# Mixture-of-experts kernel: up and down products interleaved one by one instead of in runs

## The chip, the cores and the metric

The kernel runs on one NeuronCore of a Trainium2 chip. The metric is the device time of one execution in microseconds (us). Before the change it was 950.1 us, the median of three runs (949.52 to 954.05).

## The reference

The input x has 2048 rows of 256 numbers. A graph layer adds a term to it. Then comes one transformer block: attention, a layer norm, and a mixture of eight experts of which each row uses one. Cut to the part that the change touches:

```python
t = h.reshape(b * s, d)                                  # 2048 rows of 256
probs = jax.nn.softmax(t @ gate_W + gate_b, axis=-1)
idx, gw = jnp.argmax(probs, axis=-1), jnp.max(probs, axis=-1)
hid = jax.nn.gelu(jnp.einsum('nd,edf->enf', t, W1) + b1[:, None, :])       # up, to 1024
out_all = jnp.einsum('enf,efd->end', hid, W2) + b2[:, None, :]             # down, to 256
out = jnp.einsum('ne,end->nd', jax.nn.one_hot(idx, E), out_all) * gw[:, None]
```

The kernel computes only the expert that a row chose.

## The kernel before, in words

The program has four phases, each a block in which every engine has its own instruction stream. The phases project, attend, route and experts follow one another. The change lies in the last one, `phase_experts`, which starts near 790 us.

Routing sorts the 2048 rows by expert into 23 slots of 128 rows, so each slot has one expert. A slot is worked through as follows.

- GpSimd gathers the slot's 128 rows from DRAM into `tok`, five slots ahead (`gather`, L1202). When a slot's result is ready it writes it out (`scatter`, L1208). The gather for slot s+5 stands behind the scatter of slot s in GpSimd's stream.
- TensorE turns the rows (`turn_tokens`, L1228, two transposes into `ps_t`). ScalarE and VectorE split the turned rows into two float16 parts `th` and `tl` (L1285 and L1307).
- The up weights of all experts lie in SBUF already. SyncE copies those of the slot's expert, two times 512 KB, into one of two buffers `w1_b` (L1192). It does so for slot s+2 once the last up product of slot s is done. "Staged up weights" means these buffers.
- Up: 48 matmuls (`up`, L1233). The hidden layer has eight blocks `f` of 128. Each takes six matmuls of 128 moving columns: three products of split parts times two halves of the depth. Blocks 0 to 3 go to the PSUM bank `ps_h0` and 4 to 7 to `ps_h1`, and each bank is a "half".
- ScalarE applies gelu to a half (L1295, four instructions). It waits for that half's `up_done` and for the slot's bias `b1_b`, which VectorE copies (L1313).
- VectorE splits the hidden half into two float16 parts (L1322 and L1324).
- Down: 24 matmuls of 256 moving columns into `ps_y` (`down`, L1239). The down weights are read in place. VectorE adds the bias (L1330), then the residual (L1337).

TensorE works on two slots in one `step(s)`: the up products of slot s and the down products of slot s-2. In program order, a step is 24 up, two transposes for slot s+1, 12 down, 24 up, 12 down. Each half of a step begins with its waits, and the matmuls themselves carry none. The first half waits for the slot's weights, for `th` and `tl`, for a free `ps_h0`, for both hidden halves of slot s-2 and for a free `ps_y`. The second half waits for a free `ps_h1`. `up_done` is raised after the 24 up products of each half. Steps 0 and 1 have no down products, and steps 23 and 24 have no up products, so 21 steps have both.

VectorE's order within slot s is: copy the bias, split hidden half 0 of s, split the turned rows of s+1, output of slot s-2, split hidden half 1 of s. ScalarE's order is: gelu half 0 of s, `th` of s+1, gelu half 1 of s. At slots 0, 8 and 16 every engine that needs the experts' numbers also loads a packed register (`experts`).

Of the kernel before, what the change touches and what calls it, by code (L numbers as in the profile page):

```python
# [25 lines left out]
SLOTS = (N + E * (P - 1)) // P  # L26
# [1119 lines left out]
def phase_experts(nc, T, dr):  # L1146

    HALF = FC // 2
    AHEAD, KEPT = 5, 3
    with ExitStack() as ctx:  # L1150
# [27 lines left out]
        def experts(eng, s, pack):  # L1178

            if s % PACK == 0:  # L1180
                pack = eng.value_load(packed_e[0:1, s // PACK:s // PACK + 1], min_val=0, max_val=E ** PACK - 1)
            return pack, (pack // E ** (s % PACK)) % E

        @block.sync
        def _(sp):
            pack = None
            for s in range(SLOTS):
                pack, e = experts(sp, s, pack)
                if s >= 2:
                    sp.wait_ge(up_done, (s - 2) * 2 + 2)  # L1190
                for w in ("w1h", "w1l"):
                    sp.dma_start(w1_b[w][:, s % 2, :, :],  # L1192
                                 T[w][:, bass.ds(e, 1), :, :].rearrange("p a c f -> p (a c) f")).then_inc(w1_in[s % 2], 16)
# [27 lines left out]
        @block.tensor  # L1221
        def _(pe):
            def turn_tokens(s):
                pe.wait_ge(tok_in[s % AHEAD], 16 * (s // AHEAD + 1))
                if s:
                    pe.wait_ge(tl_ready, s)
                for kc in range(KC):
                    last = nc.tensor.transpose(ps_t[:, kc * P:(kc + 1) * P], tok[:, s % AHEAD, kc * P:(kc + 1) * P], ident[:, :])  # L1228
                last.then_inc(turned, 1)

            def up(s, f, kc, w, x):
                first, last = (w, kc) == ("w1h", 0) and x is th, (w, kc) == ("w1l", KC - 1)
                return nc.tensor.matmul(ps_h[f // HALF][:, (f % HALF) * P:(f % HALF + 1) * P],  # L1233
                                        w1_b[w][:, s % 2, kc, f * P:(f + 1) * P],
                                        x[:, s % 2, kc * P:(kc + 1) * P], start=first, stop=last)

            def down(s, e, n):
                f, (x, w) = n // 3, ((0, "w2h"), (1, "w2h"), (0, "w2l"))[n % 3]
                return nc.tensor.matmul(ps_y[s % 2][:, 0:D], hid16[x][:, s % KEPT, f * P:(f + 1) * P],  # L1239
                                        T[w][:, bass.ds(e, 1), f, :].rearrange("p a d -> p (a d)"),  # L1240
                                        start=n == 0, stop=n == 3 * FC - 1)

            UP = [(f, kc, w, x) for f in range(FC) for w, x in (("w1h", th), ("w1h", tl), ("w1l", th)) for kc in range(KC)]
            PER = len(UP) // (3 * FC)

            def step(s, old_e):
                for half in range(2):
                    if s < SLOTS:
                        if half == 0:
                            pe.wait_ge(w1_in[s % 2], 32 * (s // 2 + 1))  # L1250
                            pe.wait_ge(th_ready, s + 1)
                            pe.wait_ge(tl_ready, s + 1)
                        if s:
                            pe.wait_ge(gelu_done, s * 2 + half - 1)
                    if s >= 2 and half == 0:
                        pe.wait_ge(hid_split, (s - 2) * 2 + 2)
                        if s >= 4:
                            pe.wait_ge(y_ready, s - 3)
                    if s < SLOTS:
                        for f, kc, w, x in UP[half * PER * 3 * HALF:(half + 1) * PER * 3 * HALF]:  # L1260
                            last_up = up(s, f, kc, w, x)
                        last_up.then_inc(up_done, 1)
                    if s + 1 < SLOTS and half == 0:
                        turn_tokens(s + 1)
                    if s >= 2:
                        for n in range(half * 3 * HALF, (half + 1) * 3 * HALF):
                            last_down = down(s - 2, old_e, n)
                if s >= 2:
                    last_down.then_inc(down_done, 1)

            turn_tokens(0)
            pack, of_slot = None, []
            for s in range(SLOTS + 2):
                if s < SLOTS:
                    pack, e = experts(pe, s, pack)
                    of_slot.append(e)
                step(s, of_slot[s - 2] if s >= 2 else None)
# [143 lines left out]
```

## Time and profile before

| what | value |
|---|---|
| median of three runs | 950.1 us |
| the profiled execution's own time | 949.88 us |
| its span in the profile | 948.2 us |
| granted TensorE clock, mean of the span | 0.935 of full speed |
| TensorE matmul busy | 814.6 us, 86% |
| VectorE busy | 639.3 us, 67% |
| ScalarE busy | 439.5 us, 46% |
| GpSimd busy | 290.6 us, 31% |

The span is what the profiler recorded of that execution. The 1.7 us between it and the execution's own time lie around the recorded instructions. Busy time is the time in which an engine had at least one instruction in flight. Matmuls overlap in a pipeline, so a busy TensorE can still lose time between starts; distances between the starts of matmuls tell more.

### The profile page before, as it was taken

The numbers are of one execution on the slowest core, as the hardware profiler recorded it, in microseconds if no ns is written. First come the engines' busy times: TensorE is split into PE (matmuls) and PEld (weight loads), VectorE is DVE, ScalarE is ACT, GpSimd is POOL, SyncE is SP. The second block draws the span as 40 slices with busy tenths as digits, with TensorE's granted clock in tenths as the row PEclk, the third lists the DMA queues.
The fourth block names the chain that finished last, engine by engine and source line by source line (L and its number), as shares of the span: only waits on it lengthen the run. The fifth ranks groups of instructions, "written<-read, shape, count | busy, mean of one in ns | idle before, by whom it ended". The sixth has DMA issues, their size and how long they took to land. (4 is left out here: it accounts for less than half of the span.)

```text
span 948.2 us, 19023 instructions
## 1 busy us (share of the span) xinstructions
PE 814.6 (86%) x5787; PEld 340.1 (36%) x5787; DVE 639.3 (67%) x1258; ACT 439.5 (46%) x906; POOL 290.6 (31%) x211
## 2 busy tenths in 40 slices
PE   2577773999999999999999999999996773899996
PEld 1344430222222222222222222222222563899885
DVE  4769846877777777777777777777731673566553
ACT  1557660255555555555555555555562021444442
POOL 1012234042432423423324224233250422133332
PEclk9779995699999999999999999999998775999999
DMA  8458522211111111111111111111112524577660
GB/s 321 161 168 268 185 83 74 56 52 30 55 51 51 35 47 51 51 31 53 51 48 36 49 51 36 46 53 34 45 32 87 163 67 145 216 260 250 246 225 32
DMA packets 60445, 94.73 MB, mean 100 GB/s; under 512 B 11756, under 2 KB 47536, under 8 KB 58224
## 3 DMA queue, kind: packets, MB, share of 16 engines
q1 hardware_dynamic: 46704, 69.22, 21.7%
q10 hardware_dynamic: 10752, 16.78, 5.3%
q0 software_dynamic: 2944, 8.14, 3.0%
q8 instruction: 26, 0.43, 0.2%
q14 instruction: 19, 0.16, 0.1%
HBM read 55.24 MB, written 15.61 MB: 75 GB/s over the span
## 5 line engine op out<-in xcount | busy, mean ns | idle before, releaser
L747 DVE TENSOR_REDUCE max_part<-ps_m 128x1 f32<-128x512 f32 x512 | 331.7, 683 | 108.3 <-PE ps_m L623 106.6
L730 ACT ACTIVATE p_ring<-ps_e 128x512 f32<-128x512 f32 x512 | 281.4, 595 | 264.3 <-PE ps_e L677 264.3
L623 PE MATMUL ps_m<-k_st,q_st 96*128 (+1 forms) x512 | 202.9, 397 | 31.6 <-DVE max_part L747 16.8
L607 POOL TENSOR_SCALAR stage<-stage 128x1024 f32<-128x1024 f32 x32 | 88.7, 2771 | 356.9 <-DMA stage<-in_W 356.9
L677 PE MATMUL ps_e<-q_st,k_st 98*128 98x512 f16 x512 | 195.6, 386 | 0.0
L644 PE MATMUL ps_o<-p_ring,v_head 128*32 128x512 f32 x1024 | 136.4, 605 | 0.0
L653 PE MATMUL ps_d<-p_ring,ones_b 128*32 128x512 f32 x1024 | 136.4, 604 | 0.0
L677 PEld LDWEIGHTS ps_e<-q_st,k_st 98*128 (+1 forms) x512 | 48.9, 97 | 218.1 <-issue 100.4
L1295 ACT ACTIVATE hid<-ps_h,b_b 128x128 f32<-128x128 f32 x184 | 52.7, 370 | 71.7 <-DVE b_b L1313 49.7
L623 PEld LDWEIGHTS ps_m<-k_st,q_st 96*128 96x128 f16 x512 | 50.3, 98 | 90.1 <-DVE max_part L747 53.9
L1233 PE MATMUL ps_h<-th,w1h_b 128*128 128x128 f16 x368 | 51.5, 222 | 6.0 <-DVE tl L1307 3.1
L1208 POOL DMA_INDIRECT out<-out_b,to_row x23 | 25.3, 1098 | 95.4 <-DVE out_b L1337 93.8
L1233 PE MATMUL ps_h<-tl,w1h_b 128*128 128x128 f16 x368 | 51.6, 222 | 0.0
L1233 PE MATMUL ps_h<-th,w1l_b 128*128 128x128 f16 x368 | 51.6, 222 | 0.0
L1239 PE MATMUL ps_y<-w2h,hid_l 128*128 x184 | 50.2, 273 | 0.0
L1239 PE MATMUL ps_y<-w2h,hid_h 128*128 x184 | 50.2, 273 | 0.0
L1239 PE MATMUL ps_y<-w2l,hid_h 128*128 x184 | 50.2, 273 | 0.0
L1322 DVE TENSOR_SCALAR hid_h<-hid 128x512 f16<-128x512 f32 x46 | 19.5, 423 | 31.5 <-ACT hid L1295 30.2
L653 PEld LDWEIGHTS ps_d<-p_ring,ones_b 128*32 128x32 f32 x1024 | 20.2, 108 | 52.3 <-issue 52.3
L644 PEld LDWEIGHTS ps_o<-p_ring,v_head 128*32 128x32 f32 x1024 | 20.1, 108 | 48.2 <-issue 40.1
L769 DVE COPY d_raw<-ps_d 128x512 f32<-128x512 f32 x32 | 22.1, 691 | 22.3 <-PE ps_d L653 22.3
L288 DVE CUSTOM_DVE_ANT_0 junk_v<-adj_b,xn 128x2048 f32<-128x2048 int32 x16 | 36.6, 2285 | 0.0
(191 smaller groups left out, 992.2 us busy)
## 6 DMA issues: line engine op xcount, KB each, us to landing
adj_b<-in_adj SPq DMA_DIRECT2D x16, 1024.0 KB, 7.2
stage<-in_W ACTq DMA_DIRECT2D x32, 512.0 KB, 3.4
w1h_b<-w1h SPq DMA_DIRECT2D x23, 512.0 KB
w1l_b<-w1l SPq DMA_DIRECT2D x23, 512.0 KB
k_st<-kh_scratch SPq DMA_DIRECT2D x24, 128.0 KB, 2.4
q_st<-qh_scratch SPq DMA_DIRECT2D x96, 32.0 KB, 1.7
x_all<-in_x SPq DMA_DIRECT2D x4, 512.0 KB, 5.8
hx_scratch<-x_b SPq DMA_DIRECT2D x16, 128.0 KB, 4.0
```

The source lines that it names most:

```text
L288: nc.vector.tensor_tensor_reduce(out=junk_v[:, :], in0=adj_b[:, j, :], in1=xn0[:, :], scale=1.0, scalar=0.0, op0=ALU.mult, op1=ALU.add, ac ...
L607: nc.gpsimd.tensor_scalar(raw, raw, WS, None, ALU.mult).then_inc(w_step, 1)
L623: nc.tensor.matmul(ps_m[j % 2][:, :], q_st[0:QW, c, (j // NG) * P:(j // NG + 1) * P], k_st[0:QW, par, (j % NG) * GW:(j % NG + 1) * GW].rea ...
L644: m = nc.tensor.matmul(ps_o[i * HD:(i + 1) * HD, :], v_head[:, min(n % NG, 1), j, :], p_ring[:, j % PR, :], start=g == 0, stop=g == GROUPS ...
L653: m = nc.tensor.matmul(ps_d[i * HD:(i + 1) * HD, :], ones[:, :], p_ring[:, (KG * g + i) % PR, :], start=g == 0, stop=g == GROUPS - 1, skip ...
L677: nc.tensor.matmul(ps_e[j % 2][:, :], k_st[0:QM, par, j * P:(j + 1) * P].rearrange("p a k -> p (a k)"), q_st[0:QM, c, :], start=True, stop ...
L730: nc.scalar.activation(p_ring[:, j % PR, :], ps_e[j % 2][:, :], ACT.Exp, scale=SCALE / MS).then_inc(probs_ready, 1)
L747: nc.vector.tensor_reduce(max_part[:, i:i + 1], ps_m[i % 2][:, :], AX.X, ALU.max).then_inc(piece_max[i % 2], 1)
L1208: pool.indirect_dma_start(dr["out"], bass.IndirectOffsetOnAxis(ap=T["to_row"][:, s:s + 1], axis=0), out_b[:, s % 2, :], None, bounds_check ...
L1233: return nc.tensor.matmul(ps_h[f // HALF][:, (f % HALF) * P:(f % HALF + 1) * P], w1_b[w][:, s % 2, kc, f * P:(f + 1) * P], x[:, s % 2, kc ...
L1239: return nc.tensor.matmul(ps_y[s % 2][:, 0:D], hid16[x][:, s % KEPT, f * P:(f + 1) * P], T[w][:, bass.ds(e, 1), f, :].rearrange("p a d -> ...
L1295: last = nc.scalar.activation(hid[:, f, :], ps_h[half][:, (f % HALF) * P:(f % HALF + 1) * P], ACT.Gelu_apprx_tanh, bias=b1_b[:, s % 2, f:f ...
```

## The change

The order of the matmuls within a half of a step changes. Before, a half was 24 up products, then (in half 0) the two transposes for the next slot, then 12 down products. After, a half is twelve groups of two up products and one down product. The last up product's `up_done` and the transposes come behind all twelve groups. No instruction is added or removed, and the waits stand at the head of the half as before. `PER`, 2, is the number of up products for each down product.

```diff
+                    for n in range(half * 3 * HALF, (half + 1) * 3 * HALF):
+                        if s < SLOTS:
+                            for f, kc, w, x in UP[n * PER:(n + 1) * PER]:
+                                last_up = up(s, f, kc, w, x)
+                        if s >= 2:
+                            last_down = down(s - 2, old_e, n)
                     if s < SLOTS:
-                        for f, kc, w, x in UP[half * PER * 3 * HALF:(half + 1) * PER * 3 * HALF]:
-                            last_up = up(s, f, kc, w, x)
                         last_up.then_inc(up_done, 1)
                     if s + 1 < SLOTS and half == 0:
                         turn_tokens(s + 1)
-                    if s >= 2:
-                        for n in range(half * 3 * HALF, (half + 1) * 3 * HALF):
-                            last_down = down(s - 2, old_e, n)
```

## Rows read from the trace of the kernel before

**Rows 1.** Page, part 1: busy us (share of the span) and instructions.

```profile
PE 814.6 (86%) x5787; PEld 340.1 (36%) x5787; DVE 639.3 (67%) x1258; ACT 439.5 (46%) x906; POOL 290.6 (31%) x211
```

**Rows 2.** Windows: us, busy us (instructions) by engine; granted clock, DMA share, GB/s.

```profile
811.79:934.56 122.77, 117.79 (x1552) 109.90 (x1553) 71.65 (x165) 53.37 (x188) 39.75 (x38) 1.00 0.64 228
...
857.39:862.91 5.52, 5.52 (x76) 5.24 (x74) 3.47 (x8) 2.56 (x10) 2.09 (x2) 1.00 0.65 238
```

**Rows 3.** Waits of TensorE, 812 to 934: us in total, times, longest.

```profile
PE ps_t L1228 <- DMA tok<-hx_scratch,from_row: 3.4, 5, 1.7
...
PE ps_h L1233 <- issue: 0.9, 2, 0.5
PE ps_h L1233 <- DMA w1l_b<-w1l: 0.6, 2, 0.4
```

**Rows 4.** Timeline of TensorE, 820.19 to 822.84: start, us, engine, line.

```profile
820.19 0.28 PE L1233 MATMUL ps_h<-th,w1h_b 128*128 128x128 f16 x2
...
821.53 0.27 PE L1239 MATMUL ps_y<-w2h,hid_h 128*128 x1
...
822.84 0.28 PE L1233 MATMUL ps_h<-th,w1h_b 128*128 128x128 f16 x2
```

**Rows 5.** Tile ps_h: duration ns min/median/max, first and last start.

```profile
L1233 PEld LDWEIGHTS ps_h<-th,w1l_b x368: 97/98/147, 800.6 to 933.1; 128*128 128x128 f16 x184
```

**Rows 6.** Timeline of one step, 857.39 to 862.91.

```profile
859.84 1.14 ACT L1295 ACTIVATE hid<-ps_h,b_b 128x128 f32<-128x128 f32 x4 [2.41 <-DVE b_b L1313]
...
861.01 0.43 DVE L1322 TENSOR_SCALAR hid_h<-hid 128x512 f16<-128x512 f32 x1 [1.21 <-issue]
...
861.49 0.28 PE L1233 MATMUL ps_h<-th,w1l_b 128*128 128x128 f16 x2
...
861.80 1.14 ACT L1295 ACTIVATE hid<-ps_h,b_b 128x128 f32<-128x128 f32 x4 [0.55 <-PE ps_h L1233]
...
862.08 0.42 DVE L1307 SCALAR_TENSOR_TENSOR tl<-ps_t,th 128x256 f16<-128x256 f32 x1
```

**Rows 7.** Timeline, 848 to 852: the step that starts at 845.69.

```profile
848.76 0.17 DVE L1313 COPY b_b<-b_t 128x8 f32 x1 [0.74 <-issue]
...
851.22 0.42 DVE L1307 SCALAR_TENSOR_TENSOR tl<-ps_t,th 128x256 f16<-128x256 f32 x1
...
851.87 0.27 PE L1233 MATMUL ps_h<-th,w1h_b 128*128 128x128 f16 x2 [0.43 <-issue]
```

**Rows 8.** Timeline of SyncE's queue, and of TensorE at 910.10.

```profile
810.61 0.49 SPq L1192 DMA_DIRECT2D w1h_b<-w1h  x1
...
861.97 0.49 SPq L1192 DMA_DIRECT2D w1h_b<-w1h  x1
...
868.04 0.49 SPq L1192 DMA_DIRECT2D w1h_b<-w1h  x1
...
903.24 0.48 SPq L1192 DMA_DIRECT2D w1h_b<-w1h  x1
...
910.10 0.29 PE L1233 MATMUL ps_h<-th,w1h_b 128*128 128x128 f16 x2 [0.23 <-DMA w1l_b<-w1l]
```

**Rows 9.** Chain of waits: start, us, what. A load and two gathers.

```profile
860.91 3.80 DMA tok<-hx_scratch,from_row
...
868.64 6.38 DMA w1l_b<-w1l
...
919.85 5.13 DMA tok<-hx_scratch,from_row
```

**Rows 10.** Windows, columns as in rows 2: two stretches without transfers.

```profile
814.50:815.00 0.50, 0.50 (x10) 0.48 (x9) 0.43 (x1) 0.29 (x2) 0.00 (x0) 1.00 0.00 0
...
867.50:868.00 0.50, 0.50 (x10) 0.48 (x8) 0.50 (x2) 0.12 (x1) 0.00 (x0) 1.00 0.00 0
```

**Rows 11.** DMA queues: packets, MB, share of 16 engines; 811.79 to 933.4, 869 to 870.

```profile
q8 instruction: 14, 0.23, 0.9%
...
q8 instruction: 1, 0.02, 11.6%
```

## The prediction, written before the changed kernel ran

> **What bounds the kernel now.** I read the page's busy times first, then the windows over the expert phase, then TensorE's waits there, then distances between matmul starts in the timeline, and last the streams of the other engines within one step. TensorE is the busiest engine over the whole span [rows 1], and the change touches only the 21 steps that hold both up and down products. They run from 811.79 to 934.56, 122.77 us, with the clock granted in full, 1.00, throughout [rows 2]. The reader should see in the window row that TensorE is busy for 117.8 of them.
>
> The run of 24 up products from 820.19 to 821.53 takes 1.34 us, so 55.8 ns each. The run of 12 down products from 821.53 to 822.84 takes 1.31 us, so 109.2 ns each [rows 4]. Two runs of each and the two transposes (0.22 us) make 5.52 us, and that is exactly what an undisturbed step takes [rows 2]. Twenty such steps and a last one without transposes (5.30) are 115.7 us. So TensorE loses 7.1 us in the whole stretch, and nothing that only removes waits can win more. They are, in TensorE's waits [rows 3]: gathered rows late, staged weights late, and twice an "issue". The two weight waits cost 0.5 us each against an unbroken sequence, 1.0 in all; the two "issue" waits 0.6 each, 1.2 in all; the rest, 4.9, is the gather. (The idle times in the waits are smaller because the matmul before is still in flight for some 0.2 us.)
>
> The "issue" waits aren't what the word says. In the step from 845.69 VectorE loads its packed register ahead of the bias copy, 0.74 us late [rows 7]. The gelu, the hidden split and `tl` follow late, `tl` ends at 851.64, and TensorE starts the next step at 851.87 [rows 7]. So TensorE starts 0.23 us after `tl` ends when that is what it waits for. This chain is the second limit of a step, close behind TensorE's own work.
>
> **The change part by part.**
>
> *Matmul rate.* No instruction is added. The sum of column times is the same: 24 x 55.8 + 12 x 109.2 ns = 2.65 us a half. Only the number of switches between up and down grows, from 4 to 48 a step. The trace shows both kinds of switch at no cost: the first down follows the last up, and the first up the last down, within the 0.01 us to which starts are given [rows 4]. Half of that rounding on 44 new switches would be 0.2 us a step, 4.6 in 21 steps. On the other side, 128 columns at 2.4 GHz are 53.3 ns, so 2.5 ns is all that a narrow matmul could give back: 48 x 21 x 2.5 ns = 2.5 us. A far upper bound: if a weight load were exposed for its recorded 98 ns [rows 5] instead of 55.8 once in each group, 24 x 21 x 42 ns = 21 us. I take zero, since switches and runs both show it, and keep -2.5 and +4.6 as ends; the 21 gets a small chance.
>
> The Trainium skill, "TensorE: Matmul & The Clock Gate", section on the back-to-back issue gap, gives about 81 ns per matmul of 128 columns as the sustained rate of load-and-matmul pairs, because both operations set the spacing. By that rule 24 up products would take 1.94 us, and wide matmuls between them could hide weight loads, which speaks for this change. The trace disagrees, with 1.34 us for the 24 [rows 4].
>
> *The chain to `tl`.* `up_done` of half 0 moves from behind 24 up products to behind the whole half. Its last up product now starts 11 x 0.2208 + 0.0558 = 2.485 us after the step's start. Gelu starts 0.25 us after the start of the last up product (861.55, the second matmul of the row at 861.49, to 861.80) [rows 6]. So the half-0 gelu starts at +2.74. Before, it was held by the bias, not by `up_done`, and started at 859.84, +2.45 [rows 6]. Later by 0.29. The links behind it keep their distances: split of the hidden half 1.17 later (861.01), `tl` another 1.07 later (862.08), 0.42 long [rows 6]. `tl` ended at +5.11 and now ends at +5.40. Add 0.23 and the next step can't start before +5.62 to 5.64, where TensorE would be done at +5.52. So 0.10 a step is a new wait, hidden by nothing. What is queued behind this wait is the next step's 24 up and 12 down products, since all waits stand at the half's head. In the two steps with the packed register the bias still holds gelu; gelu half 1 of the slot before now starts about 0.09 after the step's start instead of 1.1 before it, which delays the bias by 0.07: 6.18 becomes 6.25.
>
> *The transposes.* They move behind the 12 down products, 1.31 us later. Their results are wanted only by the `th` copy, which ScalarE does behind gelu half 0, at about +3.75. They end near +3.1: covered. For the gather it is a relief. A gather lands 7.3 us after the step's end that released its chain (864.71 against 857.39) [rows 2, 9]. The old deadline was one step and 1.34 us, 6.9; the new is 5.62 + 2.65 = 8.27. The longest case lands at 924.98, 8.65 after 916.33, the start of its step [rows 9]. Only that one would still be late, by 0.4. So 4.5 of the 4.9 us go.
>
> *The weight load.* This is what comes due next. SyncE waits for `up_done` of half 1, then loads for slot s+2; nothing else stands behind it in SyncE's stream but the next load. Before, its first issue came at 861.97, 0.94 before the step's end, so a load could take 0.94 + 5.52 - 0.04 = 6.42 us. After, the last up product starts at +5.36, the issue comes 0.42 later at +5.78, and the load must be there at 2 x 5.62 - 0.04 = 11.20: it may take 5.42. One microsecond of margin goes. How long do loads take? The one issued at 810.61, with no scatter or gather near it, is over by 814.5 [rows 8, 10], about 4 us. The one issued at 861.97 is over by 867.5, at most 5.5 [rows 8, 10]. Late ones: issued 868.04, landed 875.02 (868.64 + 6.38), 7.0 us; issued 903.24, landed 910.06, just ahead of the matmul at 910.10 that waited for it, 6.8 us [rows 8, 9]. These two would be late by 1.6 and 1.4. I add 1.5 for loads between the two margins, of which TensorE's waits can show nothing: 4.5 us, an estimate.
>
> What makes them late? Instruction fetches share the DMA engines: 14 in this stretch, and the one in 869 to 870 held 11.6% of 16 engines for that microsecond, so one engine alone for all of it and more, in the midst of the load issued at 868.04 [rows 11]. The load is spread over 16 engines and isn't there until the last has finished. The Trainium skill, "DMA: Bandwidth & Descriptors", section on queues, rings and completion order, says that each DMA engine takes turns between the queues that have work for it. The trace fits that; it changes no term here.
>
> *The sum.* 18 steps at 5.62, two at 6.25, one at 5.30: 119.0 us. Plus 0.4 for the gather and 4.5 for the loads: 123.9, against 122.8. That is +1.1 on the profiled 949.88, or **951.0 us**. The profiled execution is 0.2 under the median of 950.1, so this is 0.1% above the median: no change that a measurement could tell (it can tell about 0.5%, 4.75 us).
>
> **The rivals.**
>
> *A. Loads late every second time, slower.* With the load now running from about +1.2 to +4.2 of a step instead of around its start, the 14 fetches meet it as chance has it: 3 of 5.6 us, so 7 to 9 of them. Each costs what the two late ones show, 1.4 us beyond the new margin: 9 x 1.4 = 12.6. Then 119.0 + 0.4 + 12.6 = 132.0, +9.2: **959 us**. For it: both late loads are real and the margin is thin. Against: before, the same chance should have given as many late loads, and TensorE waited for two. It decides from the point where lateness passes 8 us in all, 954.9.
>
> *B. Loads in time, slightly faster.* The load's start no longer falls together with the gather's data, so it gets the clean 4 us more often, and even with a fetch stays under 5.42. Then 119.0 + 0.2: -3.6, **946.3 us**, still within 0.5%. For it: the clean load of rows 8 and 10. Against: the two late loads took some 2.8 us more than the clean 4, and half of that is enough to pass 5.42.
>
> *C. Faster by over 0.5%.* The chain to `tl` doesn't hold TensorE after all (115.7 + 1.2 for the two packed steps = 116.9), loads are in time, and wide matmuls between narrow ones give back the 2.5 ns: 116.9 - 2.5 = 114.4, -8.3, **941.5 us**; without the 2.5 ns, 944.0. Against: the latencies of the chain are the same in every step read.
>
> *D. Interleaving costs matmul rate.* Up to 21 us by an exposed weight load in each group, which hides the waits of the other terms (they overlap): about **965 us**. Against: every switch in the trace.
>
> **How the numbers follow.** The forecast 0.45, A 0.22, B 0.20, C 0.07, D 0.03, the rest unnamed. The forecast's own range is 946 to 955. Faster by over 0.5% is C: 0.07. Slower by over 0.5% is A, D and a little of the forecast: 0.28. Within 0.5%: 0.65. The range of 8 in 10 takes in B and A: 945.0 to 959.5.
>
> **What would show it.** Distances in the new timeline: two up and one down every 0.22 us (matmul rate); step starts 5.62 apart with TensorE waiting for `tl` at each (if 5.52, the chain step is wrong); gelu half 0 starting at +2.74, released by the up products, not by the bias; at most one wait for a gather (more means that the relief is wrong); waits for the staged weights summing to 3 to 6 us (under 1 is B, over 8 is A). A changed time outside the steps from 811.79 on would make the whole account wrong.

## The result, and the profile after

The changed kernel takes 954.5 us, the median of 20 runs, against 949.4 us for the kernel before, also 20 runs, measured in turn with it. The ratio is 1.0042 with a 95% interval from 1.0024 to 1.0061, so the change makes the kernel 2.3 to 5.8 us slower. The forecast was 951.0 us, with a range of 945.0 to 959.5. The size lies under the 0.5% that the prediction called the limit of a visible change. With so many runs the sign is clear all the same. The profiled execution took 955.23 us, with a span of 953.5.

The table compares the two profiled executions. A "step" is the time from its first up product to that of the next step.

| | before | after |
|---|---|---|
| start of step 0 | 800.3 | 804.0 |
| steps 2 to 22, first up product to end | 122.8 | 124.4 |
| a step with no late load and no late gather | 5.52 | 5.71 to 5.97 |
| from the end of step 22 to the end of the span | 13.6 | 13.6 |

The first row lies ahead of the change. Its 3.7 us come from the routing phase, whose program is the same in both. The second profile of the kernel before has step 0 at 800.3 again. But the kernels of the experiments have it anywhere from 800.0 to 805.7, with either order on TensorE: 800.0, 803.9 and 804.9 with runs, 800.8 to 805.7 with interleaving. So I take it for chance and go by the stretch of steps 2 to 22. I can't exclude a small part that belongs to the change.

Two windows of the profile after, the whole stretch and one step (columns as in [rows 2]):

```profile
815.47:939.83 124.36, 121.01 (x1552) 109.41 (x1553) 74.66 (x165) 52.20 (x184) 41.36 (x38) 1.00 0.62 225
827.20:832.99 5.79, 5.79 (x75) 5.22 (x76) 3.55 (x8) 2.38 (x10) 2.17 (x2) 1.00 0.69 248
```

The clock is granted in full, as before. The step of 5.79 us has TensorE busy in all of it, like the 5.52 us of [rows 2]. This is the trap of the busy column: the matmul before a wait is in flight for 0.27 us, which covers a loss of 0.2.

TensorE's waits after, 815.5 to 940 (us in total, times, longest), to hold against [rows 3]:

```profile
PE ps_h L1233 <- DMA w1l_b<-w1l: 1.5, 4, 0.5
PE ps_h L1233 <- DVE hid_l L1325: 1.4, 1, 1.4
PE ps_h L1233 <- DVE y_b_d L1331: 0.6, 1, 0.6
PE ps_h L1233 <- issue: 0.5, 2, 0.3
```

The gather's waits are gone altogether (3.4 us before). Waits for the staged weights went from two to four in this list, and to five in truth: the `y_b_d` row is the wait ahead of 916.55, where `y_b_d` had ended 0.01 us before and the staged weights had landed at 916.51. Where it is only VectorE that TensorE waits for, it starts 0.2 us after it. The `hid_l` row is the start of step 2, and it was there before as well.

The chain to `tl` in the step from 827.20. These are rows of TensorE, ScalarE and VectorE, to hold against [rows 6]:

```profile
829.76 0.28 PE L1233 MATMUL ps_h<-th,w1l_b 128*128 128x128 f16 x2
829.87 0.27 PE L1239 MATMUL ps_y<-w2l,hid_h 128*128 x1
...
830.12 1.14 ACT L1296 ACTIVATE hid<-ps_h,b_b 128x128 f32<-128x128 f32 x4 [2.00 <-DVE b_b L1314]
...
831.29 0.43 DVE L1323 TENSOR_SCALAR hid_h<-hid 128x512 f16<-128x512 f32 x1 [1.91 <-ACT hid L1296]
...
832.36 0.41 DVE L1308 SCALAR_TENSOR_TENSOR tl<-ps_t,th 128x256 f16<-128x256 f32 x1
...
832.74 0.27 PE L1239 MATMUL ps_y<-w2l,hid_h 128*128 x1
832.99 0.27 PE L1233 MATMUL ps_h<-th,w1h_b 128*128 128x128 f16 x2
833.27 0.28 PE L1239 MATMUL ps_y<-w2h,hid_h 128*128 x1
833.39 0.28 PE L1233 MATMUL ps_h<-tl,w1h_b 128*128 128x128 f16 x2
```

Read it from the top. The last up product of half 0 starts at 829.81, and gelu at 830.12, +2.92 in the step. The row names the bias copy as the releaser, but that had ended at 829.38, so it was the up products. `tl` ends at 832.77. TensorE is through with step 4's matmuls at 832.85 and could go on there, yet it begins at 832.99, 0.22 after `tl`. The last three rows show something I had not counted. After this wait the first down product starts 0.28 us after the step's start, where the pure column time of two up products gives 0.11.

### The profile page after: what moved, and what is told of

Read it like the earlier page. It is cut to its first block and busy times, and to the rows that moved or that the text cites. A ratio compares the mean times of both kernels' runs of the same rounds, so it can differ in the third digit from the quotient of the medians.

```text
span 953.5 us, 19023 instructions
## 1 busy us (share of the span) xinstructions
PE 821.2 (86%) x5787; PEld 342.1 (36%) x5787; DVE 642.5 (67%) x1258; ACT 439.2 (46%) x906; POOL 292.0 (31%) x211
## 5 line engine op out<-in xcount | busy, mean ns | idle before, releaser
L1233 PEld LDWEIGHTS ps_h<-th,w1h_b 128*128 128x128 f16 x368 | 34.6, 100 | 13.9 <-issue 7.4
```

## The experiments

Twelve kernels ran. Times are ratios to the kernel before, run in turn on the same chip. Where no ratio is given, the kernel ran once, for its profile, and only its steps are compared. All of them have the same instructions ahead of the expert phase, so I compare their profiles by the stretch of steps 2 to 22.

### The changed kernel again, and the kernel before again

> The changed kernel once more, unaltered, for a second profile. The stretch from the first up product of step 2 to the end of step 22 was 122.8 us before and 124.4 us in the first profile after; another 3.7 us of the difference between the two profiles arose ahead of step 0, where nothing was changed. If that part is chance, the stretch is again 123.5 to 125.5 us here and the time ahead of step 0 lies anywhere between the two profiles seen. If the change also costs something ahead of the expert phase, step 0 starts at 804 us again. Time against the kernel before: ratio 1.002 to 1.006.

> The kernel before once more, unaltered, for a second profile. If the difference ahead of step 0 between the profiles (800 to 804 us) is chance, step 0 starts anywhere from 800 to 804.5 us with the same program. The stretch of steps 2 to 22: 121.5 to 124 us, undisturbed steps 5.52 us, gelu of half 0 at +2.45.

The changed kernel: ratio 1.0022 (1.0003 to 1.0040, 12 runs), stretch 123.7 us, step 0 at 802.9. The kernel before: stretch 121.3 us, step 0 at 800.3. Two profiles each give differences of 1.6 and 2.3 us, about 0.2%. That is what this second ratio says too. The first ratio, 1.0042, is 4 us and so more than the stretch accounts for; its interval reaches down to 2.3 us and overlaps with the second one. The stretch of the kernel before came out just under the 121.5 to 124 that I expected.

Undisturbed steps are the same in both profiles of a kernel (5.52, and 5.71 to 5.97). What varies is which gathers and loads come late. In the second profile of the kernel before, the gather's waits are 2.1 us instead of 3.4:

```profile
PE ps_t L1228 <- DMA tok<-hx_scratch,from_row: 2.1, 6, 0.7
```

These idle times leave out the 0.2 us for which the last matmul is still in flight. By the distances between starts, the gather cost 4.8 us in the first profile and 4.1 in the second. So the gain that the change could have from the gather was somewhat smaller on average than the one profile suggested.

### Only one half of each step interleaved

```diff
-                        if s >= 2:
+                        if s >= 2 and half == 0:
                             last_down = down(s - 2, old_e, n)
                     ...
+                    if s >= 2 and half == 1:
+                        for n in range(half * 3 * HALF, (half + 1) * 3 * HALF):
+                            last_down = down(s - 2, old_e, n)
```

> Only the first half of each step is interleaved; the second half has its 24 up products first, then the 12 down products. So up_done of half 1, and with it the load of the next weights, comes as early as before, while gelu of half 0 is still late. If the chain from the late gelu to tl holds TensorE (my theory): steps of 5.75 to 5.95 us as in the changed kernel, no wait for staged weights, no wait for gathered rows, stretch of steps 2 to 22 about 122.2 us, ratio 0.999 to 1.001. If late weight loads are what costs (rival): undisturbed steps fall back to 5.52 us and the stretch to about 117.5 us, ratio 0.995.

Ratio 0.9993 (0.9969 to 1.0018), stretch 122.0 us. Steps are 5.73 to 5.90, and 5.95 and 5.99 where the packed register is loaded. No load and no gather is late. So the long steps come without any late load. The rival falls.

The mirror image has the second half interleaved and the first as before:

> Only the second half of each step is interleaved; the first half has up products, transposes, down products as before. So gelu of half 0 starts at +2.45 again, but the weight load is issued 1.2 us later than before and the transposes stand early. If the chain to tl is what lengthens every step: undisturbed steps are 5.5 to 5.6 us again; the gather's waits come back (about 4.9 us), and a load may take only 5.2 us, so 3 to 6 loads are late by 0.5 to 1.6 us: stretch 124 to 127 us, ratio 1.002 to 1.005. If interleaving by itself slows every step (rival, matmul rate): steps of 5.65 us or more even where nothing is waited for.

Ratio 1.0015 (0.9991 to 1.0039), stretch 121.5 us. Undisturbed steps are 5.52 and 5.53 us: interleaving has no matmul rate of its own. Gelu of half 0 starts at +2.53, and the chain has 0.1 us to spare. I expected a stretch of 124 to 127 and was too high. The gather's waits came back: 1.4 us in TensorE's waits, 3.4 by the distances between starts. Three loads were late, by 0.2, 0.6 and 0.3, so by 1.0 in all. When the load starts 1.2 us later, it no longer runs together with the gather's data. A load without a fetch takes 4.2 to 4.3 us, where it took 4.6 to 5.3 before; the gather takes 3.7 us on average in both.

### Late transposes alone

```diff
-                    if s + 1 < SLOTS and half == 0:
-                        turn_tokens(s + 1)
                     if s >= 2:
                         for n in range(half * 3 * HALF, (half + 1) * 3 * HALF):
                             last_down = down(s - 2, old_e, n)
+                    if s + 1 < SLOTS and half == 0:
+                        turn_tokens(s + 1)
```

> The kernel before with one thing of the change alone: the two transposes for the next slot stand behind the 12 down products of half 0 instead of ahead of them. Runs of 24 and 12 stay. If the change's one gain was the later deadline of the gather: the waits for gathered rows fall from 4.9 us to 0.5 or less, undisturbed steps stay at 5.52, the two late loads stay (1.0 us), stretch 118.0 to 118.7 us, ratio 0.995 to 0.996. Rival: tl depends on the transposes too, so moving them lengthens the chain to tl: steps of 5.6 us or more and no gain.

Ratio 0.9966 (0.9947 to 0.9986), stretch 117.4 us, where 118.0 to 118.7 was expected. Steps are 5.52 us wherever no wait is listed, but for one of 5.67 ahead of a load that landed just too late, and the gather no longer appears in TensorE's waits (815.5 to 933):

```profile
PE ps_h L1233 <- DVE hid_l L1324: 1.4, 1, 1.4
PE ps_h L1233 <- issue: 0.7, 2, 0.5
PE ps_h L1233 <- DMA w1l_b<-w1l: 0.4, 1, 0.4
```

This is the change's one gain by itself, 0.14% to 0.53% faster than the kernel before. The interleaving around it turns the gain into a loss.

### `tl` ahead of the hidden split, in the changed kernel

```diff
-                split_hidden(s, 0)
                 if s + 1 < SLOTS:
                     split_tokens(s + 1)
+                split_hidden(s, 0)
```

> The changed kernel, with one exchange in VectorE's order: the split of the next slot's turned rows (tl) stands ahead of the split of hidden half 0 instead of behind it. So tl ends about 0.5 us earlier and TensorE's order is untouched. If the wait for tl lengthens the steps (my theory): undisturbed steps fall from 5.75 to 5.95 us to 5.5 to 5.65, the stretch of steps 2 to 22 falls from 123.7 to 124.4 us to 119 to 121, since the loads' margin shrinks by 0.4 and more of them come late; ratio to the kernel before 0.996 to 0.999. If the interleaved order costs by itself, steps stay at 5.75 us or more.

TensorE's order is exactly the changed kernel's, and the steps are back at TensorE's own pace:

```profile
826.60:832.12 5.52, 5.52 (x77) 5.25 (x75) 3.56 (x9) 2.56 (x9) 2.16 (x2) 1.00 0.74 265
...
830.82 0.42 DVE L1308 SCALAR_TENSOR_TENSOR tl<-ps_t,th 128x256 f16<-128x256 f32 x1 [1.74 <-ACT th L1286]
```

`tl` now ends 0.9 us ahead of the next step instead of holding it. That settles the cause of the long steps: the wait for `tl`. The stretch is 120.9 us, within the 119 to 121 expected. It pays for the faster steps with late loads, the largest wait from step 3 on being 0.9 us instead of 0.6.

The ratio, 1.0021 (1.0006 to 1.0035), missed the expected 0.996 to 0.999. The start of the phase is one reason. TensorE's waits in the phase, then what stands around the start of step 2 (the wait of its weight loads, SyncE's issue of the load for slot 2, and the last rows of VectorE), then two windows in step 2, 814 to 818:

```profile
PE ps_h L1233 <- DVE hid_l L1325: 2.9, 1, 2.9
PE ps_h L1233 <- DMA w1l_b<-w1l: 2.1, 3, 0.9
```

```profile
PEld ps_h L1233 <- DMA w1l_b<-w1l: 3.1, 1, 3.1
...
807.57 0.53 SPq L1192 DMA_DIRECT2D w1h_b<-w1h  x1
...
811.28 0.42 DVE L1308 SCALAR_TENSOR_TENSOR tl<-ps_t,th 128x256 f16<-128x256 f32 x1 [1.48 <-ACT th L1286]
...
813.14 0.69 DVE L1325 SCALAR_TENSOR_TENSOR hid_l<-hid,hid_h 128x512 f16<-128x512 f32 x1
```

```profile
814.00:816.00 2.00, 2.00 (x18) 1.76 (x17) 0.00 (x0) 0.00 (x0) 0.00 (x0) 0.58 0.47 182
816.00:818.00 2.00, 2.00 (x18) 1.68 (x16) 0.00 (x0) 0.00 (x0) 0.00 (x0) 0.57 0.00 0
```

Step 2 begins at 813.84, after a wait of 2.9 us instead of 1.4. The wait is put down to `hid_l`, but the split that ends there is slot 1's, which step 2 doesn't need, and it ends only 0.01 us before. `tl` had ended at 811.70. What came last were the staged weights of slot 2: issued at 807.57, their last part landed at 813.80, 6.2 us later, with an instruction fetch from 810.61 to 811.49 in its midst. So this is one more late load, and not the new order on VectorE. A version below has the same order and its loads in halves, and there step 2 starts 0.21 us after `tl`.

After the wait the granted clock is 0.58, most of the time the lower level of 1.2 GHz, until 818, and step 2 takes 7.2 us. From the start of step 0 to that of step 3 this version takes 19.4 us, the changed kernel 17.2 and the kernel before 17.0. These 2.2 to 2.4 us my expectation left out. The ratio lies some 4 us above the middle of what I expected, so a part of the miss stays open, and no second profile shows whether that load is always late. From step 3 on the version does what it should.

### Shorter loads

```diff
+                    cols = FF if s < 2 or w == "w1h" else 2 * P
-                    sp.dma_start(w1_b[w][:, s % 2, :, :],
+                    sp.dma_start(w1_b[w][:, s % 2, :, 0:cols],
```

> The changed kernel, with the second weight copy of each slot (w1l) cut from 1024 to 256 columns for each depth half from slot 2 on; the up products of those slots read stale columns, and everything else is the same. So 640 KB instead of 1 MB is loaded for each slot. If late loads cost what the traces after show (4 to 5 waits, 2 us in all): no wait for staged weights is left, steps stay at 5.75 to 5.95 us, stretch 122 us. If the loads also delay other things (gelu, the gather, the tl chain), steps fall below 5.7 us.

No wait for weights is left, and the steps stay at 5.73 to 5.99 us (6.05 in one with the packed register). The stretch is 122.9 us, against 124.4 and 123.7. So late loads are worth 0.8 to 1.5 us of the changed kernel's time, and the long steps don't depend on them.

### Gather ahead of scatter

```diff
-                scatter(s)
                 if s + AHEAD < SLOTS:
                     gather(s + AHEAD)
+                scatter(s)
```

> The changed kernel, with GpSimd issuing the gather for slot s+5 ahead of the scatter of slot s. In the profile after, the first hidden split (hid_h) of about every second step takes 0.6 us instead of 0.43 when it begins shortly after a gather's issue, and those are the steps of 5.95 us instead of 5.77. If GpSimd's work for the gather holds VectorE up: with the gather 1.5 us earlier the long hid_h is gone or sits in other instructions (it then meets the scatter's issue, so it may not go wholly), and steps are 5.75 to 5.8 throughout; stretch 122.3 to 123 us. If the long hid_h has another cause, the steps of 5.95 stay.

First the rows of the changed kernel that gave rise to it. VectorE's `hid_h` and GpSimd's gather, in a step of 5.97 us and in the next of 5.79:

```profile
824.72 0.98 POOL L1202 DMA_INDIRECT tok<-hx_scratch,from_row  x1 [0.30 <-issue]
830.50 0.97 POOL L1202 DMA_INDIRECT tok<-hx_scratch,from_row  x1 [0.30 <-issue]
...
825.33 0.60 DVE L1323 TENSOR_SCALAR hid_h<-hid 128x512 f16<-128x512 f32 x1 [1.75 <-ACT hid L1296]
...
831.29 0.43 DVE L1323 TENSOR_SCALAR hid_h<-hid 128x512 f16<-128x512 f32 x1 [1.91 <-ACT hid L1296]
```

The instruction that begins 0.61 us after the gather takes 0.60, and the one that begins 0.79 after it takes 0.43. With the gather moved, all `hid_h` of the stretch take at most 429 ns:

```profile
L1323 DVE TENSOR_SCALAR hid_h<-hid x42: 426/427/429, 816.4 to 937.9; 128x512 f16<-128x512 f32 x42
```

The steps of 5.95 are gone, and undisturbed ones are 5.71 to 5.84. So GpSimd's work on the gather held VectorE up, 0.17 us in some steps, and the late gelu had moved `hid_h` into its way. The gain doesn't show in the total. The stretch is 124.3 us, not 122.3 to 123, because six loads came late, by 3.3 us in all.

### Down products from a fixed expert

```diff
-                                        T[w][:, bass.ds(e, 1), f, :].rearrange("p a d -> p (a d)"),
+                                        T[w][:, 0, f, :],
```

> The changed kernel, with the down products always reading the weights of expert 0, so their addresses no longer come from a register; the output then belongs to the wrong expert. In the profiles after, the first down products of a half that began with a wait start 0.1 to 0.17 us late, and gelu of half 0 starts at +2.88 instead of the +2.74 that I predicted. If TensorE's sequencer needs that time for the register addresses once its queue has run empty: gelu of half 0 at +2.74 to 2.78, steps 5.62 to 5.80 instead of 5.75 to 5.95, stretch about 122 us. If it comes from the wait itself, nothing changes.

Gelu of half 0 starts at +2.79 or +2.80 in every step without a packed register, against +2.84 to 2.97 (once 3.06), and the shortest steps are 5.65 to 5.67 instead of 5.71 to 5.77. So the down products' addresses from a register do cost about 0.1 us after each wait. That TensorE's queue has run empty then is my reading of it. The other 0.05 between 2.74 and 2.79 doesn't belong to the wait: with `tl` first, steps that follow without any wait have gelu at +2.79 as well. The stretch is 122.5 us, with four late loads.

### Three versions meant to beat both

The first adds an early bias copy to the late transposes. VectorE copies the bias of slot s+1 between the output of slot s-2 and the second hidden split of slot s.

```diff
+                if s + 1 < SLOTS:
+                    pack, e = experts(dve, s + 1, pack)
+                    of_slot.append(e)
+                    bias(s + 1, e)
                 split_hidden(s, 1)
```

> The kernel before with the transposes behind the down products of half 0, and VectorE copying the next slot's bias (and loading the packed register for it) ahead of the second hidden split of the slot before. Gelu of half 0 then starts at about +1.6 us, as soon as its up products are done, instead of +2.45, and tl ends at about +4.3. The chain to tl no longer holds the two steps with a packed register (0.6 us each), so all undisturbed steps are 5.52 us; what is left are late loads, 0 to 1.5 us: stretch 115.7 to 117.2 us, against 117.4 with late transposes alone. Ratio to the kernel before 0.993 to 0.996. If tl was not what made those two steps long, they stay at 6.0 to 6.2 us.

Ratio 1.0017 (0.9994 to 1.0039), stretch 121.6 us. The two steps with the packed register fall to 5.52, as expected, which shows that they had waited for `tl`. But loads and gathers come late as they didn't in the version without the early bias:

```profile
PE ps_h L1233 <- DMA w1l_b<-w1l: 2.7, 4, 0.9
PE ps_t L1228 <- DMA tok<-hx_scratch,from_row: 1.9, 2, 1.5
```

I expected 115.7 to 117.2 and missed. Load and gather run together in every step, but they do so with late transposes alone too, at the same 5.52 us a step and with the same issue at +4.57. Here a load without a fetch takes 5.6 to 5.9 us instead of 5.0 to 5.4, and a gather 4.2 on average instead of 3.8. Why they are slower stays open.

The second cuts each load in two by columns, so that each half has a deadline of its own. The third does the same, and `tl` first, on the interleaved order.

```diff
+                for half in range(2):
                     if s >= 2:
-                        sp.wait_ge(up_done, (s - 2) * 2 + 2)
+                        sp.wait_ge(up_done, (s - 2) * 2 + half + 1)
+                    cols = slice(half * HALF * P, (half + 1) * HALF * P)
...
+                        pe.wait_ge(w1_in[s % 2][half], 32 * (s // 2 + 1))
```

> Runs of up and down products, late transposes and early bias as in the run before, and the weight load cut in two by columns: the half for blocks 0 to 3 is issued once half 0 of the up products of slot s-2 is done, the other half after half 1, and TensorE waits for each at its own half. So each half load may take 9 us or more in place of 6.4. If late loads are all that keeps this order from TensorE's own pace: no wait for staged weights is left and the stretch is 115.7 to 117 us; ratio to the kernel before 0.992 to 0.995. If the collision of load and gather is a matter of bandwidth and not of deadlines, the gather's waits grow (1.9 us in the version with whole loads) and the stretch stays above 118 us.

> The changed kernel's interleaved order, with the two costs that the change brought taken away: tl is split ahead of hidden half 0, and the weight load is cut in two as in the other kernel of this call. If interleaving has no cost of its own, all steps are 5.52 to 5.56 us and the stretch is 116 to 117 us, the same as with runs within 0.5 us, ratio 0.992 to 0.995. If the order itself costs something (the late start of the first down products after a wait), the stretch is 1 to 2 us longer than with runs.

With runs: ratio 0.9983 (0.9965 to 1.0001), stretch 120.0 us. No load is late, but the gather's waits are 3.0 us, and a gather takes 4.4 us on average. It came out as the rival in the expectation said, and the forecast of 115.7 to 117 missed. With the interleaved order: ratio 0.9931 (0.9910 to 0.9952, six runs), 945.6 us, stretch 118.0 us, undisturbed steps 5.52:

```profile
816.02:934.06 118.04, 116.67 (x1553) 109.89 (x1554) 74.32 (x167) 52.68 (x186) 41.37 (x38) 1.00 0.74 236
```

This version beats both kernels. The ratio is as expected, but the stretch is over the 116 to 117 that I gave it, and 2 us under that with runs, not within 0.5 of it. It also saves 1.2 us ahead of step 2, which starts 10.3 us after step 0 instead of 11.5. So the interleaved order is no worse than runs once `tl` and the loads are seen to. Why the gather is late more often with runs (3.0 us of waits) than interleaved (1.4 us) stays open. The two differ in when the first half load is issued, +1.7 or +2.9 us in the step, and in VectorE's order, and no run separates these.

## Why the prediction was right, and where it was not

**The outcome.** 951.0 was forecast as the likeliest and a slight loss of 0.1%. Measured are 0.2 to 0.4%. The stretch was forecast at 123.9 us, and is 124.4 and 123.7 in two profiles. That closeness owes something to two errors of opposite sign:

| term of the sum | forecast | measured in the first profile |
|---|---|---|
| steps without late loads, 21 together | 119.0 | 122.2 |
| gather still late | 0.4 | 0 |
| late loads | 4.5 | 2.2 |
| stretch | 123.9 | 124.4 |

The 2.2 are five steps of 6.08 to 6.35 us, each less 5.77.

**Matmul rate: right.** Two up and one down product take 0.22 us, as they did in runs. The kernel with only the second half interleaved has steps of 5.52 us. The weight loads had nothing to gain from wide neighbours. Rival D and the 2.5 ns of rival C are out.

**The chain to `tl`: right in its mechanism, too small in size.** The step fell due at `tl`, as said, and `tl` first removed the wait. The term was put at 0.10 us a step and measured 0.19 to 0.45. The missing part has three sources. I took the time from the last up product to gelu, 0.25 us, from half 1 of a step. For half 0 it is 0.31, as step 2 of the kernel before shows, where the last up product starts at 813.07 (the second matmul of the first row) and releases gelu:

```profile
813.02 0.28 PE L1233 MATMUL ps_h<-th,w1l_b 128*128 128x128 f16 x2
...
813.38 1.14 ACT L1295 ACTIVATE hid<-ps_h,b_b 128x128 f32<-128x128 f32 x4 [1.80 <-PE ps_h L1233]
```

With it the forecast +2.74 becomes +2.79. Gelu started at +2.84 to 2.97, because after a wait the first down product starts late, by its register address (0.1 us, gone with a fixed expert). And in some steps `hid_h` took 0.60 instead of 0.43 us, by the gather's issue on GpSimd. I had taken the links behind gelu as fixed distances; one of them depended on what GpSimd did at that moment. The two steps with a packed register were 6.06, not 6.25, and 5.89 and 5.75 in the second profile. I had put the second gelu of the slot before 0.09 us behind the start of such a step, worked out with a step of 5.52. The step before took 5.75, so this gelu started 0.05 us ahead of it (850.88 against 850.93), and the bias copy, which holds the next gelu, ended at +3.16 instead of the +3.24 of before, not later.

**The transposes and the gather: right.** The later deadline removed all waits for gathered rows, and alone it makes the kernel 0.34% faster. Its value of 4.5 us was read from one profile; in the second the gather cost 4.1 us where it had cost 4.8 in the first.

**The weight load: right in direction, too large in size.** Of the loads issued in steps 2 to 20, five took 6.2 us and came late, and nearly all the rest took 4.2 to 4.4. I expected a margin of 5.42, and with longer steps it was about 5.8. I expected lateness of 1.4 to 1.6 for each late one, after loads of 6.8 and 7.0 us; but the load no longer ran together with the gather, so a late one was shorter as well. Here is one of the five, in the chain, with SyncE's issue and TensorE's start:

```profile
875.28 5.58 DMA w1l_b<-w1l
```

```profile
874.68 0.48 SPq L1192 DMA_DIRECT2D w1h_b<-w1h  x1
...
880.91 0.29 PE L1233 MATMUL ps_h<-th,w1h_b 128*128 128x128 f16 x2 [0.37 <-DMA w1l_b<-w1l]
```

The load issued at 874.68 landed at 880.86. An instruction fetch lies in the midst of it, 877.7 to 878.6, and in the midst of each of the other four:

```profile
q8 instruction: 1, 0.02, 6.1%
```

The Trainium skill, "DMA: Bandwidth & Descriptors", section on queues, rings and completion order, has each DMA engine take turns between the queues that have work for it. The traces agree: with a fetch of 16 KB in its midst, a load that takes 4.2 us alone takes about 2.0 more. For three of the five, all but one of the load's 32 completions had arrived 4.2 us after the issue, and the last at 6.2: one part alone was late. It depends on when the fetch begins. In all five that is 3.0 to 3.1 us after the issue. In the second profile three loads with such a fetch took 6.2 us again, but three whose fetch began 1.0 to 1.2 us after the issue took 5.3 to 5.5 and came in time, and fetches from 3.9 us on cost at most 0.7. With a fixed expert one that began at 4.3 us cost 2 us again, so the moment isn't all of it. No run moved a fetch, so this is not shown by experiment.

**The rivals.** A asked for 7 to 9 late loads at 1.4 us; there were five at 0.3 to 0.6, and three in the second profile. A let chance place the fetches. That was only half so: the loads of slots 7, 10, 13, 19 and 22 are the ones held up in the first profile, with shorter loads and with the gather moved, and those of slots 10 and 13 in the second profile too. B, loads in time, is half true: with shorter loads the stretch is still 122.9, since the chain to `tl` costs more than I gave it. C fell with the chain.

## What to carry to other kernels

When two kinds of work are interleaved, each one's result comes out at the end of both, so look first at which chain starts from the earlier of the two results and how much it had to spare. Here 0.2 us of spare time a step was enough to decide the sign. A reordering can hold a gain and a loss that nearly cancel; take its parts one at a time, since one of them (the later transposes) was worth keeping alone. When a wait is put down to an instruction that ended only 0.01 us before, look for a transfer that landed at that moment. And where waits come from transfers that collide, two profiles are the least on which to put a number.

## What the runs showed of the hardware that I had not expected

- After a wait of TensorE, a down product with a register address starts about 0.1 us late (0.16 to 0.28 us into the step, once 0.37, against 0.11 to 0.12 with a fixed address); in an unbroken stream it starts at 0.11 with a register address too.
- VectorE's float32 to float16 scaling of 128x512 took 604 ns instead of 427 when it began some 0.6 us after GpSimd began to issue an indirect gather, and 429 at most once the gather was moved. In six profiles, each one that began 0.55 to 0.77 us after that moment ended 1.20 to 1.22 us after it, and those that began up to 0.49 or from 0.78 us on were not lengthened. The Trainium skill, "SBUF — State Buffer", section on terms, says that VectorE and GpSimd share a port pair which one holds alone while the other waits. That would explain it; the runs show the dependence on the gather's time, not the port.
- A weight load of 1 MB inside SBUF takes 4.2 us alone, 4.6 to 5.3 us beside a gather in the kernel before, and 6.2 us with an instruction fetch that begins 3 us after its issue.
